# Binary stage: pairs of sign blocks are added on VectorE, a few signs move there, and the lists are new

## The chip, the cores and the metric

The kernel runs on one core of one Trainium2 chip. The metric is the device time of one execution in microseconds (us). Before the change three runs took 692.03, 692.06 and 700.5 us; the median is 692.06 us.

## The reference, cut to what matters

The program takes 32 sequences of 128 tokens through an embedding and four layers, each an attention-like part and a feed-forward part. The change lies in the last part, a feed-forward layer with binary weights that every token chooses for itself:

```
gate = sigmoid(x @ proj_w.T + proj_b) > 0.5      # 8 gates for each token
w    = einsum('be,eio->bio', gate, weight)       # 64 x 64 weights for each token
y    = einsum('bi,bio->bo', sign(x), sign(w)) * scale
h    = h + y
```

So for each token 64 x 64 sums over its open gates are formed, only their signs are kept (+1, 0 or -1), and these are added up with the signs of x over the 64 inputs i.

## The kernel before, in words

**Units.** The 32 sequences are four units (0 to 3) of eight. A unit is two lanes of 512 tokens (four sequences each) and has its own buffers, its own semaphores and its own two PSUM banks b0 and b1, so that units only compete for engines.

**Lists.** The order of the work on each engine is written out by hand: `TURNS` holds a string for each engine, and a digit in it stands for the next step of that unit (s, t and b are set-up work). Each engine carries out its instructions in the order of its list, and an instruction that waits holds up everything behind it on that engine. The stages before the binary one are long chains through all engines; each unit passes them in order, and the units are staggered, so unit 0 reaches the binary stage first and unit 3 last.

**The binary stage of a unit** has 16 groups (8 groups of inputs by 2 lanes) of four blocks, 64 blocks in all; a block is two inputs i with their 64 outputs o, for one lane's 512 tokens. A group runs like this:

- TensorE spreads the signs of x with a matmul into b0 (spots3, L1029).
- VectorE multiplies b0 with the gates and writes the votes xs (L1503, 128x512).
- Four times: TensorE multiplies xs with w3z into b0 (L1040, fp32r, 512 columns); ScalarE takes the sign of b0 into one of eight slots of sg, in bf16 (L715); and TensorE adds the slot into b1 with sum3 (L1018, bf16, 512 columns, in `add_up`), which it keeps one block behind.

Each unit has the one bank b0 for all this: the next matmul into it waits for the sign of the last block (semaphore s_made), so the steps of one unit follow each other. A sign waits until the sum matmul that read its slot eight blocks ago is done (sum_made). After 64 blocks ScalarE scales b1 (L718), TensorE turns it back (L807), VectorE adds it to h (L1315), and SyncE stores the unit.

Just before the stage VectorE makes a unit's gates (L1495, twice). The constants sel1, sum3 and spots3 arrive with the DMA of `binary` and are turned to bf16 by ScalarE in its set-up work (L576, L580).

Of the kernel before, what the change touches and what calls it, by code (L numbers as in the profile page):

```python
# [22 lines left out]
BLOCKS = E3 // 2  # L23
SUMS = 8
# [22 lines left out]
        "st000001111100001001010100100101010100101010210222201010210210210203121212123333121212123331231222332323"  # L47
        "3232323232323232323323333333330000000001111111112222222223333333330123"
    ),
    "POOL": (  # L50
        "sttttttttt0ttt1tttttttttttttt0ttt23123000000111101121222230233332301000030010111211112322222333030202330"
        "0331110111222222333333"
    ),
# [7 lines left out]
    "PE": (  # L61
        "sbbbbbbbbbbbbbbbbbbbbbbbbbbbbbbbtbbbbbbb0bbb01bb0101bbbbbbbb1bbb0bb000101111t22012tt03003030020130010110"
        "02011002012200101100101100301100103213020101300101100201121002201322102130021210210012201102112212112233"
        "33102031203212103212131323032312321332232332232033223203321302131230132203233201302302302302130301133030"
        "03303013323231231021011011201301311321312230101201212123223322222223021301301323323323323302103103010023"
        "02300231013001310033113011101202211011033232122010212020220010020010032203002300231003003103300123001002"
        "11300311021100311002001301102110311001100001001101120011300112100311020113011001100310021100223221102211"
        "00220011200122003112203221100223110021130022133002233011223300112233001213001122331002233110223311002233"
        "11020311002213300221133022113300221133200113220013322003322011332211332001132200113322100332211332200332"
        "11032211003322001133221003322110023311022311002233001133221003322110023311022311002233001133221003322110"  # L70
        "23311032211332211332213322113321132211332211332213322113321132211332213322133223323223322332233223323223"
        "3223322332233232233223322332332333333333333333333"
    ),
    "DVE": (
        "s000sss011101100222020011033301310012000000000000001300000101111111111111111111111tttttttttttttttttttttt"
        "ttt0t0tt0tttttt20210332022102310210330221030122022221022102221022230122220132032101303333333330130333102"
        "31033332103210201201201201201210200102102030030310231201202310031020301230003200032131121320312103213121"
# [19 lines left out]
def columns(widths):  # L97
    at, out = 0, {}
    for name, width in widths:
# [26 lines left out]

CBIN = columns([("sel1", LANES * E1), ("sum3", LANES * P),
                ("spots3", LANES * D), ("own3", E3)])
CSEL = columns([("sel1", LANES * MT * P), ("sum3", LANES * P),
                ("spots3", LANES * GROUPS * P)])  # L130


def tower(nc, ids, emb_w, logs, wa, wb, wc, wd, wup, wrow, binary, ballots, out):
# [6 lines left out]
    with ExitStack() as ctx:  # L140
# [248 lines left out]
        with nc.Block() as block:  # L389
# [333 lines left out]
            def _(pe):  # L723
# [28 lines left out]
                def program(u):  # L752
# [93 lines left out]
                    for i in range(LANES * E0):  # L846
                        e, l = divmod(i, LANES)
                        yield
                        if i:
                            pe.wait_ge(hid_gated[u], HG_M0 + i - 1)  # L850
# [776 lines left out]
```

## Time and profile before

| what | us |
|---|---|
| median of three runs | 692.06 |
| the profiled execution, its own time | 693.0 |
| its span, first to last instruction | 691.2 |
| PE busy in the span | 584.9 |
| VectorE (DVE) busy | 487.5 |
| ScalarE (ACT) busy | 304.9 |
| GpSimd (POOL) busy | 183.6 |

The profile is one execution. The own time is 1.8 us over the span, and the median lies 0.94 us below the own time. Busy shares over the whole span mix stages with different limits; the units' gates (L1495) begin at 483.3 us for unit 0 and at 566.7 us for unit 3, so the binary stage fills the last 200 us, at first beside the earlier stages of the other units and from 568 us alone. A matmul's duration in the profile overlaps the next one's, so PE's busy time says less than the number of matmuls in a stretch.

### The profile page before, as it was taken

The page shows a single profiled execution, that of the slowest core. Times are in us where ns is not written, and L with a number is a line of the kernel's source. Part 1 is how long each engine was busy: PE and PEld are TensorE (multiplying, and loading weights), DVE is VectorE, ACT ScalarE, POOL GpSimd, SP SyncE. Part 2 cuts the span into 40 slices and gives each one's busy share as a digit, 9 for nine tenths or more (in the row PEclk, how much of TensorE's full clock was granted, in tenths as well). Part 3 has the DMA queues.
Part 4 walks back from the last instruction along what each step waited for, and adds up shares of the span by engine and source line. Part 5 has one row for each costly group of instructions (what it writes and reads, how often), then busy time and mean ns, then how long its engine had stood idle before and what let it go on. Part 6 is the DMA issues. An engine that isn't in the chain of part 4 may idle for free.

```text
span 691.2 us, 8576 instructions
## 1 busy us (share of the span) xinstructions
PE 584.9 (85%) x3086; PEld 328.2 (47%) x3086; DVE 487.5 (71%) x921; ACT 304.9 (44%) x529; POOL 183.6 (27%) x146
## 2 busy tenths in 40 slices
PE   6783529999999999988888875777899999999995
PEld 5562316444345355455744543444545554445431
DVE  0548689997778987988688899898988853323320
ACT  0311231110011123353446654314576689999872
POOL 6784000000220411442326243734132410000000
PEclk9996669999999999999699988756999999999995
DMA  8310314689854542100000122102130000000001
GB/s 206 115 23 1 93 40 134 207 202 294 240 192 138 174 131 77 46 2 1 1 1 0 41 84 79 46 0 76 51 123 1 1 1 0 1 0 16 16 1 30
DMA packets 30778, 49.86 MB, mean 72 GB/s; under 512 B 8400, under 2 KB 8656, under 8 KB 30736
## 3 DMA queue, kind: packets, MB, share of 16 engines
q1 hardware_dynamic: 29136, 46.82, 22.5%
q10 hardware_dynamic: 576, 1.45, 0.9%
q0 software_dynamic: 1024, 1.05, 0.7%
q8 instruction: 24, 0.39, 0.2%
q14 instruction: 18, 0.15, 0.1%
HBM read 47.86 MB, written 1.44 MB: 71 GB/s over the span
## 4 chain that ended last, share of the span: by engine, by line
PE 48%; DVE 29%; issue 8%; POOL 7%; ACT 5%; DMA 2%; DVEq 0%; ACTq 0%
PE ps L1040 9%; PE ps L779 7%; PE ps L1018 7%; PE ps L772 5%; PE ps L773 3%; DVE hid L1301 3%; POOL sq L445 3%; POOL inv_std L478 3%; PE ps L894 3%; DVE total L1196 2%; DVE xn L1199 2%; DVE xs L1233 2%; PE ps L767 2%; PE ps L1029 2%; DVE var L1205 2%
## 5 line engine op out<-in xcount | busy, mean ns | idle before, releaser
L715 ACT ACTIVATE hid<-ps 128x512 bf16<-128x512 f32 x256 | 135.5, 624 | 32.9 <-PE ps L1040 30.9
L478 POOL TENSOR_TENSOR inv_std<-var,neg_half 128x8 f32<-128x8 f32 x44 | 75.8, 1724 | 185.1 <-DVE var L1205 184.8
L1040 PE MATMUL ps<-xs,w3z 128*128 128x512 f32 x256 | 117.5, 523 | 5.9 <-ACT hid L715 4.6
L772 PE MATMUL ps<-xs,up_hi 128*128 128x512 f32 x192 | 95.6, 498 | 22.5 <-DVE hid L1301 14.2
L1018 PE MATMUL ps<-hid,kbin 128*128 128x512 bf16 x256 | 100.0, 393 | 0.2 <-ACT hid L715 0.2
L1503 DVE TENSOR_TENSOR xs<-ps,big_a 128x512 fp32r<-128x512 f32 x64 | 43.4, 688 | 74.5 <-PE ps L1029 74.4
L772 PEld LDWEIGHTS ps<-xs,up_hi 128*128 128x128 f32 x192 | 37.4, 195 | 89.1 <-issue 36.3
L773 PE MATMUL ps<-xs,up_lo 128*128 128x512 f32 x192 | 78.2, 407 | 0.0
L624 ACT ACTIVATE hid<-ps,kd 128x512 f32<-128x512 f32 x64 | 43.9, 687 | 71.1 <-PE ps L913 40.9
L779 PE MATMUL ps<-hid,kb 128*64 128x512 f32 x256 | 67.5, 622 | 0.0
L1040 PEld LDWEIGHTS ps<-xs,w3z 128*128 128x128 f32 x256 | 49.1, 193 | 35.1 <-ACT hid L715 20.0
L596 ACT ACTIVATE sq<-xn 128x512 f32<-128x512 f32 x44 | 27.7, 630 | 63.1 <-DVE xn L1199 63.0
L1301 DVE SCALAR_TENSOR_TENSOR hid<-ps,floor,big_a 128x512 f32<-128x512 f32 x64 | 47.2, 744 | 5.5 <-PE ps L773 5.1
L767 PE MATMUL ps<-ka,xn 128*128 128x128 f32 x144 | 26.6, 319 | 27.3 <-DVE xn L1211 26.3
L1018 PEld LDWEIGHTS ps<-hid,kbin 128*128 128x128 bf16 x256 | 24.8, 97 | 45.5 <-issue 34.8
L779 PE MATMUL ps<-hid,kd 128*64 128x512 f32 x128 | 37.9, 674 | 8.5 <-DVE hid L1310 7.7
L773 PEld LDWEIGHTS ps<-xs,up_lo 128*128 128x128 f32 x192 | 37.7, 196 | 4.4 <-issue 1.9
L1211 DVE TENSOR_TENSOR xn<-xn,inv_std 128x512 f32<-128x512 f32 x36 | 28.0, 779 | 14.0 <-POOL inv_std L478 13.7
L767 PEld LDWEIGHTS ps<-ka,xn 128*128 128x128 f32 x144 | 19.9, 166 | 37.5 <-DVE xn L1211 28.9
L445 POOL DMA_INDIRECT sq<-emb_w,ids_sb x32 | 33.2, 1038 | 11.1 <-issue 9.2
L1205 DVE TENSOR_REDUCE var<-sq 128x8 f32<-128x520 f32 x44 | 30.1, 687 | 4.3 <-ACT sq L596 3.7
L607 ACT ACTIVATE xs<-ps 64x512 fp32r<-64x512 f32 x32 | 18.9, 591 | 27.6 <-PE ps L767 27.2
(254 smaller groups left out, 990.2 us busy)
## 6 DMA issues: line engine op xcount, KB each, us to landing
big_a<-gates_out SPq DMA_DIRECT2D x64, 256.0 KB, 3.8
fm<-gates_out SPq DMA_DIRECT2D x32, 256.0 KB, 3.9
xT<-gates_out SPq DMA_DIRECT2D x32, 256.0 KB, 3.8
big_a<-gates_out SPq DMA_DIRECT2D x32, 128.0 KB, 2.9
fm<-gates_out SPq DMA_DIRECT2D x16, 128.0 KB, 2.9
xT<-gates_out SPq DMA_DIRECT2D x16, 128.0 KB, 3.0
hid<-wup SPq DMA_DIRECT2D x4, 391.0 KB, 13.0
out<-h SPq DMA_DIRECT2D x4, 256.0 KB, 2.6
```

The lines of the kernel that those rows point to most:

```text
L445: pool.indirect_dma_start(y[u][:, j, :], None, emb_w, bass.IndirectOffsetOnAxis(ap=ids_sb[:, SEQS * u + j:SEQS * u + j + 1].bitcast(U32), ...
L478: G.tensor_tensor(inv_std[u][:, :], var[u][:, :], neg_half[:, :], ALU.pow).then_inc(norm_rstd[u], 1)
L624: act.activation(hid[u][:, i % LANES, m % RING, :], b0, func, bias=bias).then_inc(hid_made[u], 1)
L715: act.activation(sg[u][:, n % SUMS, :], b0, ACT.Sign).then_inc(s_made[u], 1)
L767: last = pe.transpose(b0[:, tile(t)], pair(xn[u], t), ident)
L772: pe.matmul(b0, up_hi[:, a:a + P], xs[u][:, l, :], start=True, stop=False)
L773: return pe.matmul(b0, up_lo[:, a:a + P], xs[u][:, l, :], start=False, stop=(name != "w1_1"))
L779: last = pe.matmul(ps[u][half(l), 1, :], weights, hid[u][:, l, m % RING, :], start=False, stop=stop)
L1018: pe.matmul(b1, chosen("sum3", n // BLOCKS % LANES, 0), sg[u][:, n % SUMS, :], start=(n == 0), stop=(n == LANES * GROUPS * BLOCKS - 1)).th ...
L1040: pe.matmul(b0, w3z[:, j, 2 * b:2 * (b + 1), :].rearrange("p i o -> p (i o)"), xs[u][:, l, :], start=True, stop=True).then_inc(w_made[u], 1)
L1205: V.tensor_reduce(var[u][:, :], sq[u][:, :, :], X, ALU.add).then_inc(norm_step[u], 1)
L1301: V.scalar_tensor_tensor(hid[u][:, l, e % RING, :], b0, floor0[:, e:e + 1], slots[u][i % SLOTS], ALU.max, ALU.mult).then_inc(hid_gated[u], 1)
```

## The change

Three things change in the binary stage, and with them the lists of all engines.

1. VectorE adds the signs of two blocks (2p and 2p+1) of a unit in place in sg (`paired`, bf16, 128x512), and one sum matmul takes the pair: 32 for a unit in place of 64. The sum matmuls wait for the addition (hid_ready, the renamed hid_gated, counts on) and come later behind their blocks: pair 2k-2 after the spots matmul of group k, pair 2k-1 after its second block.
2. Of every 16 blocks the last two (`shared`) have their signs made by VectorE (`clipped`): min and max clip b0 to ±2^-126, and the pair's sum matmul uses tiny3, which is sum3 times 2^126. ScalarE makes 56 signs of a unit in place of 64, VectorE 8.
3. tiny3 is a new constant: 256 more columns in the DMA of `binary`, and one more copy to bf16 on ScalarE in the set-up.

The new lists have 32 turns fewer for each unit on PE, 8 fewer on ACT, 40 more on DVE. They are also ordered anew from the early stages on. Counted in them (on ACT a unit's first 57 turns are earlier stages, the last one is L718; on DVE the first 180 are earlier stages):

| turns of the binary stage | before | after |
|---|---|---|
| ACT: signs of units 0, 1, 2 ahead of unit 3's first sign | 35, 24, 9 | 28, 20, 3 |
| ACT: signs of units 1, 2, 3 done at unit 0's last turn | 54, 40, 32 | 52, 35, 32 |
| ACT: signs of units 2, 3 done at unit 1's last turn | 51, 42 | 42, 39 |
| ACT: signs of unit 3 done at unit 2's last turn | 56 of 64 | 56 of 56 |
| DVE: turns of units 0, 1, 2 ahead of unit 3's first votes | 9, 6, 3 | 24, 18, 2 |

The turns of the last row are all votes before; after they are 8, 6 and 1 votes, 25 additions and 4 clips.

```diff
 BLOCKS = E3 // 2
+PAIRS = LANES * D // 4
+TINY = 2.0 ** -126
 SUMS = 8
...
     "ACT": (
-        "sss01000111203001010111222ttt333222323323300000001010011101010010201120002012023110310202131132131220133"
-        "10101231022233222021223001321332132032133301103020302302313010120110320331001112231312313202112200220302"
-        "02032013023031012303022013013101030013110102030110120123301011010010212210230102012332102101023023123012"
-        "30101230231231023101023021321302130120320321321301201320321320312103201320321031210230132032103121023013"
-        "203210310213213232131213213232131213213213232323232323232323232323232333333333"
+        "sss01000111203001011011222ttt333222333232300010011001100011120012130030020002302113013212011330021122131"
+        "10331110202232210232132031230031233233232120333110000212301203131201001301201212003133112113220223300323"
+        "22301203203011323030200111012320101011033011110000112000022301010101332021021321313232120123103213203210"
+        "21303032032011010310320121201201332312312012031032032132102303023023101013013022102102113321321320123132"
+        "3123122332321333222233232322332323223323233323"
     ),
...
-CBIN = columns([("sel1", LANES * E1), ("sum3", LANES * P),
+CBIN = columns([("sel1", LANES * E1), ("sum3", LANES * P), ("tiny3", LANES * P),
                 ("spots3", LANES * D), ("own3", E3)])
-CSEL = columns([("sel1", LANES * MT * P), ("sum3", LANES * P),
+CSEL = columns([("sel1", LANES * MT * P), ("sum3", LANES * P), ("tiny3", LANES * P),
                 ("spots3", LANES * GROUPS * P)])
...
+        HR_M0, HR_M2, HR_M3 = 1, 1 + LANES * E0, 1 + LANES * (E0 + MT)
...
+
+        def shared(n):
+            return n % 16 >= 14
...
-                    for name, each in (("sel1", F1), ("sum3", 1)):
+                    for name, each in (("sel1", F1), ("sum3", 1), ("tiny3", 1)):
...
                     for n in range(GROUPS * LANES * BLOCKS):
+                        if shared(n):
+                            continue
                         yield
                         act.wait_ge(w_made[u], n + 1)
                         if n >= SUMS:
-                            act.wait_ge(sum_made[u], n - SUMS + 1)
+                            act.wait_ge(sum_made[u], (n - SUMS) // 2 + 1)
                         act.activation(sg[u][:, n % SUMS, :], b0, ACT.Sign).then_inc(s_made[u], 1)
                     yield
-                    act.wait_ge(sum_made[u], LANES * GROUPS * BLOCKS)
+                    act.wait_ge(sum_made[u], PAIRS)
...
-                    def add_up(n):
-                        yield
-                        pe.wait_ge(s_made[u], n + 1)
-                        pe.matmul(b1, chosen("sum3", n // BLOCKS % LANES, 0), sg[u][:, n % SUMS, :],
-                                  start=(n == 0), stop=(n == LANES * GROUPS * BLOCKS - 1)).then_inc(sum_made[u], 1)
-
-                    n = 0
-                    for j in range(GROUPS):
-                        for l in lanes:
+                    def add_up(p):
+                        yield
+                        pe.wait_ge(hid_ready[u], HR_M3 + p)
+                        pe.matmul(b1, chosen("tiny3" if shared(2 * p) else "sum3", 2 * p // BLOCKS % LANES, 0), sg[u][:, 2 * p % SUMS, :],
+                                  start=(p == 0), stop=(p == PAIRS - 1)).then_inc(sum_made[u], 1)
+
+                    for n in range(LANES * GROUPS * BLOCKS):
+                        j, l, b = n // (LANES * BLOCKS), n // BLOCKS % LANES, n % BLOCKS
+                        if b == 0:
                             yield
                             if n:
                                 pe.wait_ge(s_made[u], n)
                             else:
                                 pe.wait_ge(dve_step[u], DV_G3B)
                             pe.matmul(b0, chosen("spots3", l, j), sx[u], start=True, stop=True).then_inc(rep_made[u], 1)
-                            if n:
-                                yield from add_up(n - 1)
-                            for b in range(BLOCKS):
-                                yield
-                                if u == 0 and n == 0:
-                                    pe.wait_ge(w3_ready, 1)
-                                if b == 0:
-                                    pe.wait_ge(u_made[u], LANES * j + l + 1)
-                                else:
-                                    pe.wait_ge(s_made[u], n)
-                                pe.matmul(b0, w3z[:, j, 2 * b:2 * (b + 1), :].rearrange("p i o -> p (i o)"),
-                                          xs[u][:, l, :], start=True, stop=True).then_inc(w_made[u], 1)
-                                if b:
-                                    yield from add_up(n - 1)
-                                n += 1
-                    yield from add_up(n - 1)
+                            if n >= BLOCKS:
+                                yield from add_up(n // 2 - 2)
+                        yield
+                        if u == 0 and n == 0:
+                            pe.wait_ge(w3_ready, 1)
+                        if b == 0:
+                            pe.wait_ge(u_made[u], n // BLOCKS + 1)
+                        else:
+                            pe.wait_ge(s_made[u], n)
+                        pe.matmul(b0, w3z[:, j, 2 * b:2 * (b + 1), :].rearrange("p i o -> p (i o)"),
+                                  xs[u][:, l, :], start=True, stop=True).then_inc(w_made[u], 1)
+                        if b == 1 and n >= BLOCKS:
+                            yield from add_up((n - 3) // 2)
+                    yield from add_up(PAIRS - 2)
+                    yield from add_up(PAIRS - 1)
                     yield from turn_back(AC_F3)
...
-                    for j in range(GROUPS):
-                        for l in lanes:
-                            yield
-                            if j == 0:
-                                dve.wait_ge(dve_step[u], (DV_G3A, DV_G3B)[l])
-                            dve.wait_ge(rep_made[u], LANES * j + l + 1)
-                            V.tensor_tensor(xs[u][:, l, :], b0, big_a[u][:, l, :], ALU.mult).then_inc(u_made[u], 1)
+                    def spread_votes(k):
+                        l = k % LANES
+                        yield
+                        if k < LANES:
+                            dve.wait_ge(dve_step[u], (DV_G3A, DV_G3B)[l])
+                        dve.wait_ge(rep_made[u], k + 1)
+                        V.tensor_tensor(xs[u][:, l, :], b0, big_a[u][:, l, :], ALU.mult).then_inc(u_made[u], 1)
+
+                    def clipped(n):
+                        yield
+                        dve.wait_ge(w_made[u], n + 1)
+                        if n >= SUMS:
+                            dve.wait_ge(sum_made[u], (n - SUMS) // 2 + 1)
+                        V.tensor_scalar(sg[u][:, n % SUMS, :], b0, TINY, -TINY, ALU.min, ALU.max).then_inc(s_made[u], 1)
+
+                    def paired(p):
+                        yield
+                        dve.wait_ge(s_made[u], 2 * p + 2)
+                        to = sg[u][:, 2 * p % SUMS, :]
+                        V.tensor_tensor(to, to, sg[u][:, (2 * p + 1) % SUMS, :], ALU.add).then_inc(hid_ready[u], 1)
+
+                    yield from spread_votes(0)
+                    for k in range(LANES * GROUPS):
+                        yield from paired(2 * k)
+                        for n in range(BLOCKS * k, BLOCKS * (k + 1)):
+                            if shared(n):
+                                yield from clipped(n)
+                        if k + 1 < LANES * GROUPS:
+                            yield from spread_votes(k + 1)
+                        yield from paired(2 * k + 1)
                     yield from add_turned(PE_T3, b0, H_OUT)
...
         "sum3": np.concatenate([row[:, None] + D * l == i[None, :] for l in range(LANES)], 1),
```

## Rows read from the trace of the kernel before

**Rows 1.** The page, busy tenths in 40 slices of 17.3 us, clock in tenths.

```profile
PE   6783529999999999988888875777899999999995
...
DVE  0548689997778987988688899898988853323320
...
PEclk9996669999999999999699988756999999999995
```

**Rows 2.** Windows: stretch, length; busy of PE, PEld, DVE, ACT, POOL; PEclk, DMA share, GB/s.

```profile
440.00:460.00 20.00, 11.48 (x46) 8.06 (x46) 19.64 (x37) 4.81 (x8) 8.44 (x6) 0.68 0.03 13
485.20:566.70 81.50, 75.70 (x354) 41.00 (x352) 64.35 (x101) 54.49 (x96) 24.07 (x15) 1.00 0.11 34
570.50:633.40 62.90, 62.90 (x275) 30.48 (x273) 20.25 (x30) 60.98 (x123) 0.00 (x0) 1.00 0.00 1
651.10:671.20 20.10, 19.38 (x65) 8.13 (x64) 4.64 (x7) 16.24 (x30) 0.00 (x0) 1.00 0.05 14
671.20:691.20 20.00, 11.68 (x27) 4.26 (x27) 2.77 (x4) 6.12 (x11) 0.00 (x0) 0.62 0.10 26
```

**Rows 3.** The chain of waits from 545 us to the end, shares by line.

```profile
by line: PE ps L1040 38.3%; PE ps L1018 30.5%; PE ps L1029 8.0%; ACT hid L715 6.4%; issue 1.9%; PE ps L807 1.8%; DVE hid L1480 1.6%; DVE xs L1503 1.3%; POOL hid L541 1.2%; DVE big_a L1477 0.9%; DVE big_a L1472 0.8%; DVE hid L1472 0.8%; PE p
```

**Rows 4.** Windows of the signs alone (L715): ACT busy; PEclk, DMA share, GB/s.

```profile
485.20:570.50 85.30, 37.49 (x68) 1.00 0.11 33
570.50:633.40 62.90, 60.98 (x123) 1.00 0.00 1
```

**Rows 5.** Timeline of ScalarE: start, length, line, tiles, count, idle before.

```profile
585.71 8.43 ACT L715 ACTIVATE hid<-ps 128x512 bf16<-128x512 f32 x17 [0.28 <-PE ps L1040]
...
633.43 0.85 ACT L718 ACTIVATE fm<-ps,kd 128x512 f32<-128x512 f32 x1
...
651.11 0.75 ACT L718 ACTIVATE fm<-ps,kd 128x512 f32<-128x512 f32 x1
...
660.59 4.79 ACT L715 ACTIVATE hid<-ps 128x512 bf16<-128x512 f32 x8 [1.15 <-PE ps L1040]
666.50 4.78 ACT L715 ACTIVATE hid<-ps 128x512 bf16<-128x512 f32 x8 [1.13 <-PE ps L1040]
...
679.78 0.60 ACT L715 ACTIVATE hid<-ps 128x512 bf16<-128x512 f32 x1 [2.28 <-PE ps L1040]
681.26 0.60 ACT L715 ACTIVATE hid<-ps 128x512 bf16<-128x512 f32 x1 [0.88 <-PE ps L1040]
...
685.52 0.69 ACT L718 ACTIVATE fm<-ps,kd 128x512 f32<-128x512 f32 x1 [0.70 <-PE ps L1018]
```

**Rows 6.** Waits of VectorE, 485 to 570 us: total us, times, longest.

```profile
DVE h L1489 <- PE ps L1003: 5.1, 3, 2.3
DVE xn L1211 <- POOL inv_std L478: 3.7, 5, 1.8
```

**Rows 7.** Groups of VectorE by form: count, busy us, mean ns, idle before.

```profile
L1503 DVE TENSOR_TENSOR xs<-ps,big_a 128x512 fp32r<-128x512 f32 x64 | 43.4, 688 | 74.5 <-PE ps L1029 74.4
...
L1495 DVE TENSOR_SCALAR big_a<-ps,kd 128x512 f32<-128x512 f32 x8 | 5.7, 744 | 2.2 <-PE ps L1012 2.2
...
L1477 DVE TENSOR_TENSOR big_a<-big_a,hid 128x512 f32<-128x512 f32 x8 | 5.5, 682 | 0.0
...
L1254 DVE TENSOR_TENSOR fm<-fm,gs 128x256 f32<-128x256 f32 x4 | 1.7, 422 | 0.1
```

**Rows 8.** Timeline of VectorE, 540 to 570 us.

```profile
545.98 0.68 DVE L1503 TENSOR_TENSOR xs<-ps,big_a 128x512 fp32r<-128x512 f32 x1
546.57 0.68 DVE L1477 TENSOR_TENSOR big_a<-big_a,hid 128x512 f32<-128x512 f32 x1
...
566.71 1.41 DVE L1495 TENSOR_SCALAR big_a<-ps,kd 128x512 f32<-128x512 f32 x2 [2.17 <-PE ps L1012]
```

**Rows 9.** Instructions that touch the tile kbin: ns least, median, most, times, forms.

```profile
L576 ACT ACTIVATE kbin<-hid x2: 402/720/1039, 99.8 to 100.8; 128x1024 bf16<-128x1024 f32 x1, 128x256 bf16<-128x256 f32 x1
```

**Rows 10.** DMA issues: count, KB each, median us to landing.

```profile
hid<-binary SPq DMA_DIRECT2D x1, 228.0 KB, 17.5
```

More of the change, by code:

```diff
@@ L65 @@
[L65 to L69, printed above, removed]
@@ new lines @@
+        "22111333333121220203202332302323232232332233231023123231223323123023230223230322132332233232303230130130"
+        "10000000020201213213130113120301101121021213110331201210232222232132231233103323002333332223312032011300"
+        "32002130123100130001101011210112203110330101221223310322132022033023022033013230023103003100100110120011"
+        "10120110012013001030213001111020101030100111300010021100201001101021300112032100231103213022130011232213"
+        "32011230012233120322113210332113002210330013201312201332001120100312203311203122001132012001332203110323"
@@ L82 @@
-        "22231220223233123023133223033331323303333213033231023102310231023120312031203123012312312323233233"
+        "s000sss011101100222020011033301310010000000010000001230001100011111111111111111111tttttttttttttttttttttt"
+        "tt202tt0tttttt0tt212012031320130230130221031220322101322013201223012323012320323310132323012302132032310"
+        "13333033101010101202212010103333120221020010130303003120201213210310231123102310232103203213023000230100"
+        "23120323012311023210321321100000132132131023013012322121332323221321313211311320132000222032322233333232"
@@ new lines @@
+        "32223000320332200301011001203122203232233111231333311011011031010000001110010020221210012303310300000003"
+        "12221000000211232311231121321121313213101312103310131111300222210302103232120302013032130312231002312220"
+        "23213021202130232013232032301303232312321323230103013313031321012112213100302312310231233002312120123300"
+        "21312203120302132302021302123023013303213123020121302133001132023120101332300102231100233122031123300112"
+        "10213122001323022113300123300231201302013320211302031312021311002233021223100312310303210210321330221132"
@@ L83 @@
+        "31132121322132322333233223233223233223223232332333"
     ),
@@ L317, in tower @@
         rep_made = signal("rep_made")
-        hid_gated = signal("hid_gated")
+        hid_ready = signal("hid_ready")
         down_done = signal("down_done")
@@ L357, in norm_at @@
             return NORM_N * ln + part
-        GATE_DMAS = {HG_M0: 1, HG_M2: 2}
+        GATE_DMAS = {HR_M0: 1, HR_M2: 2}
         def gate_landed(first, i):
-            earlier = 16 * LANES * E0 // SLOTS if first == HG_M2 else 0
+            earlier = 16 * LANES * E0 // SLOTS if first == HR_M2 else 0
             return earlier + 16 * GATE_DMAS[first] * (i // SLOTS + 1)
+        def shared(n):
+            return n % 16 >= 14
         def half(l):
@@ L418, in spread_gates @@
                         if i >= SLOTS:
-                            sp.wait_ge(hid_gated[u], first + i - SLOTS)
+                            sp.wait_ge(hid_ready[u], first + i - SLOTS)
                         n = P // per
@@ L427, in program @@
                     for i in range(LANES * E0):
-                        yield from spread_gates(HG_M0, i, 0, i // LANES, 1)
+                        yield from spread_gates(HR_M0, i, 0, i // LANES, 1)
                     yield from save_gates(AC_G2, 1, E2)
                     for i in range(LANES * MT):
-                        yield from spread_gates(HG_M2, i, 1, 2 * (i // LANES), 2)
+                        yield from spread_gates(HR_M2, i, 1, 2 * (i // LANES), 2)
                     yield
@@ L485, in shift @@
                             for slot in range(SLOTS):
-                                pool.wait_ge(gate_in[u][slot], gate_landed(HG_M0, LANES * E0 - SLOTS + slot))
+                                pool.wait_ge(gate_in[u][slot], gate_landed(HR_M0, LANES * E0 - SLOTS + slot))
                         if u == 0:
@@ L1601, in laid_out @@
         "sum3": np.concatenate([row[:, None] + D * l == i[None, :] for l in range(LANES)], 1),
+        "tiny3": np.concatenate([row[:, None] + D * l == i[None, :] for l in range(LANES)], 1) / TINY,
         "spots3": both(row[:, None] == j[None, :]),
```

43 lines of the change are left out of this document (17 added, 26 removed).

## The prediction

> **What bounds the kernel now.** I read the page's 40 slices first, then windows over the last 200 us, the chain of waits from 545 us on, and the units' marks on ScalarE. In the slices VectorE stands at 8 to 9 tenths up to slice 32 and at 2 to 3 tenths from there on, while PE stays at 9 to the end [rows 1]. So two regimes meet at about 568 us, where unit 3 enters the binary stage (its gates start at 566.71) [rows 8].
>
> Before that, from 485.2 to 566.7 us, VectorE is busy 64.35 of 81.5 us [rows 2]; its 17.15 idle us are mostly waits of one unit's chain for PE or POOL [rows 6]. Unit 3 gets to its binary stage when VectorE has worked off the earlier stages.
>
> After it, from 570.5 to 633.4 us, all four units are in the binary stage. PE runs 275 matmuls in 62.9 us without idle time, 0.229 us each [rows 2]. A group has 9 of them (one spots, four w3z, four sums): 2.06 us, or 0.515 us for a block; the lists have 122 signs in this stretch, and 62.9/122 is the same 0.516. The chain of waits says it too: from 545 us on the sum matmuls are 30.5% and the w3z matmuls 38.3%, the signs 6.4% [rows 3]. ScalarE is close behind: its signs are busy 60.98 us [rows 4], but overlap; in a stretch without idle time 17 take 8.43 us, so (8.43 - 0.60)/16 = 0.49 us from start to start [rows 5].
>
> When unit 0 (633.43) and unit 1 are done, nothing is full. Two units then need 5.91 us for a group of each (660.59 to 666.50) [rows 5], 1.48 us for a block of a unit: matmul, sign, matmul, through the one bank b0.
>
> **The change part by part**, as four terms: unit 3's first sign, the stretch of four units, the tail behind unit 0's last sign, and what lies around the span.
>
> *Sum matmuls.* 128 of 256 go. In the stretch of four units a group has 7 matmuls, 7 x 0.229 = 1.60 us. PE is then no longer what is late: ScalarE is next.
>
> *Signs moved.* ScalarE makes 3.5 signs a group, 3.5 x 0.49 = 1.71 us.
>
> *Work added to VectorE.* For each group: votes 0.688 us as before, two additions, half a clip. The clip reads PSUM and has 512 elements with two scalar steps, as the gates of L1495: 744 ns [rows 7]. No row shows an addition of two bf16 tiles. The nearest rows are an f32 one of the same bytes (128x256, 422 ns) and one of the same elements (128x512, 682 ns) [rows 7]. I take 0.42, the row of equal bytes, since the operation, SBUF on both sides and the bytes per partition are the same; 0.68 is the other end. The Trainium skill, page "VectorE: DVE Perf Modes", section "The perf-mode tier table (the rule you actually need)", says that an operation of two tensors runs at twice the rate if both are bf16 in SBUF; the page's formula for f32, (N + 151)/0.96 ns, would with half the cycles give an estimate of 424 ns. Its f32 value of 691 ns agrees with the 682 ns here, no run here shows the bf16 one, and by this rule the other end would drop out and the sum stay as it is.
>
> A group then costs VectorE 0.688 + 0.844 + 0.372 = 1.90 us by durations. Instructions that wait for nothing start 0.59 us apart at 0.68 us duration (545.98, 546.57) [rows 8], so some 0.09 less each: 1.59 us. VectorE becomes as full as ScalarE.
>
> *Term 1, unit 3's first sign.* Now it comes at about 570.5 us. Ahead of unit 3's first votes the new list has 25 additions and 4 clips more and 3 votes fewer: 25 x 0.422 + 4 x 0.744 - 3 x 0.688 = 11.5 us more for VectorE, against 17.15 us of gaps. On the other side the new lists put 51 signs (58 blocks) ahead of unit 3 where there were 68, so ten blocks less of PE's work. Bounds: 5 us earlier (ten blocks x 0.515, all additions in gaps) and 11.5 later (none in gaps). I take 4 later: the additions are bound to signs and fit the gaps only in part.
>
> *Term 2, four units.* From unit 3's first sign to unit 0's last turn the lists have 175 - 51 = 124 signs of ScalarE, 124/0.875 = 142 blocks, 35.4 groups. ScalarE: 124 x 0.49 = 60.8 us. VectorE: 35.4 x 1.59 to 35.4 x 1.90 = 56 to 67 us. PE: 35.4 x 1.60 = 57 us. I take 62 (now 62.9, for 122 blocks). So this stretch does not get shorter; it does twenty blocks more.
>
> *Term 3, the tail.* Now 57.8 us (633.4 to 691.2), with 32 signs of unit 3 ahead; then 24 signs, 27.4 blocks. While unit 1 ends, unit 3 has 7 signs, 8 blocks at 1.6 us (between 1.48 and the present 10 signs in 17.7 us, 633.43 to 651.11) [rows 5] = 12.8. Then 17 signs, 19.4 blocks x 1.48 = 28.7, since two units are bound by their own round trips and not by an engine. Then the last sum, 0.70, and from L718 to the end 5.7 [rows 5]. The last pair is made by a clip and an addition: 0.14 + 0.42 more. Sum 48.5; bounds 47.6 and 49.9.
>
> *New waits.* A sum matmul waits for an addition; behind it PE's queue holds the matmuls of all units. It stands two blocks behind the signs that it needs, 2.4 us at two units' pace, so an addition has to be that late before PE stops. On VectorE an addition waits for the second sign of its pair, and another unit's votes may stand behind it; I let this into term 2's upper half. ScalarE's wait for a free slot looks back eight blocks and stays met.
>
> *Set-up.* 256 more columns of `binary`: 131 KB more on a transfer of 228 KB that takes 17.5 us to land [rows 10], and one copy like that of sum3, 402 ns at about 100 us [rows 9]. I cost both at nothing: the transfer shares the first 20 us with six others and the constants are copied 80 us later; without that cover it would be about a microsecond. SP and POOL issue what they did before, in another order; the early stages' new order is in term 1's bounds.
>
> Sum: 570.5 + 4 + 62 + 48.5 = 685.0 us of span, against 691.2. The own time is 1.8 more, 686.8; the median of the runs lies 0.94 below the profiled time, so I forecast **686 us**.
>
> **The rivals.**
>
> A, *the gaps take it all.* The additions fill VectorE's 17.15 us, the ten postponed blocks bring unit 3 in 5 us earlier, and ScalarE runs at its own pace: 570.5 - 5 + 60.8 + 47.6 = 673.9, so 675 us. For it: the gaps are larger than the added work. Against it: they come from chains that a list does not shorten.
>
> B, *VectorE's queue is the new bound.* All 11.5 us come before unit 3, and the four units go at VectorE's durations: 570.5 + 11.5 + 67 + 49.9 = 699, so 700 us. The same time comes out if the order of the lists and not PE set the 0.515 us (142 x 0.515 = 73): then the change doesn't do what it says, 697 us. For it: VectorE is busy at 79% before 566.7. Against it: PE's 275 matmuls leave no idle time.
>
> C, *the tail at half clock.* With two units PE had 65 matmuls in 20.1 us at a granted clock of 1.00 (2.4 GHz); in the last 20 us, with one unit and 27 matmuls, it was 0.62, and from 440 to 460 us, with 46, it was 0.68 [rows 2]. Two units would now issue 65 x 7/9 = 51. At half clock (1.2 GHz) a block takes 1.48 us (679.78 to 681.26), against 2 x (4.79 - 0.60)/7 = 1.20 within a group now [rows 5]: 19.4 x 0.28 = 5.4 us, so 691 us. The Trainium skill, "TensorE: Matmul & The Clock Gate", Part 1, says that the slow clock is the default and activity releases it; that speaks against taking matmuls away, and the fall at the end of this trace agrees.
>
> D, *the bf16 addition costs as many elements, 0.68 us.* Then a group costs VectorE 0.688 + 1.364 + 0.372 = 2.42 us, and four units take 35.4 x 2.42 = 85.8 us; ahead of unit 3 there are 18 us more, half of it in gaps: 570.5 + 9 + 85.8 + 48.5 = 713.8, so 715 us. It decides from an addition of 0.50 us on, where a group reaches the present 2.06 us. For it: the row of equal elements. Against it: the row of equal bytes.
>
> **How the numbers follow.** The forecast (678 to 694) gets 0.42, A (668 to 678) 0.24, B (694 to 705) 0.12, C 0.08, D (706 to 725) 0.14. Two per cent of 692.06 is 13.8 us, about what can be told from no change here: faster is below 678.2, slower above 705.9. So faster 0.24 (A), same 0.62 (forecast, B, C), slower 0.14 (D). The range leaves out D and the lower quarter of A: 672 to 705 us.
>
> **What would show it.** Additions (in `paired`) near 0.42 us and clips near 0.74; in the stretch of four units PE with gaps, signs 0.49 us apart on ScalarE, VectorE at 90% or more; unit 3's gates between 562 and 578 us; L718 of units 2 and 3 within some 4 us of each other, with a granted clock of 1.00 until then. I am wrong if additions take 0.5 us or more, if unit 3's gates come after 580 us, or if PE sits before sum matmuls waiting for VectorE.

## The result, and the profile after

The changed kernel takes **706.32 us** (median of four runs, 703.84 to 708.73) against 693.07, the median of four runs of the kernel before: a ratio of 1.0168, 95% interval 1.0087 to 1.0248. A second measurement gave 707.45 us and 1.0149, interval 1.0087 to 1.0212. Forecast were 686 us in a range of 672 to 705. So the change makes the kernel 1.5 to 1.7% slower, where I expected no difference or a little gain; both intervals lie above 1 and reach past 1.02. One thing is needed to read the numbers below: a kernel's runs spread (59 further ones of the kernel before lay between 690.0 and 707.0 us at mean granted clocks of 0.912 to 0.885, so the 692.06 that I started from is near the lower end), a ratio leaves out the runs over 1.5% above the quickest of their kernel, and the profiles of three experiments (paired sums in the old order, half signs, no clips) are of such runs.

The profiled execution of the changed kernel has a span of 705.0 us and an own time of 706.85. Three rows of its 40 slices (17.6 us each), beside [rows 1]:

```profile
PE   7684649999889999899599668557987889999985
...
DVE  0548788985589789876977996998788987888755
...
PEclk9995569999999999998799989875997899999999
```

From 440 us on VectorE now stays at 7 to 9 tenths until the last two slices, where before it fell to 2 or 3 some 120 us ahead of the end; PE has 7s and 8s from 511 to 581 us, just before all four units are in the binary stage, where it had 9s. The three stretches of the prediction, and the last 40 us of the four-unit one that the experiments are compared on (busy of PE, PEld, DVE, ACT, POOL; clock, DMA share, GB/s), beside [rows 2]:

```profile
485.20:581.20 96.00, 81.65 (x320) 45.64 (x325) 82.36 (x133) 48.84 (x85) 24.97 (x16) 0.87 0.14 45
585.00:655.20 70.20, 67.33 (x239) 32.17 (x245) 57.11 (x122) 63.06 (x123) 0.00 (x0) 1.00 0.00 1
600.00:640.00 40.00, 38.15 (x139) 18.73 (x141) 34.22 (x73) 35.86 (x70) 0.00 (x0) 1.00 0.00 1
655.20:705.00 49.80, 38.63 (x120) 15.53 (x120) 30.10 (x59) 29.70 (x54) 0.00 (x0) 0.97 0.08 22
```

The marks that bound them: the gates (L1502, that was L1495) of units 0 and 3 on VectorE and the units' last turn (L726, that was L718) on ScalarE, beside [rows 5, 8]. Between two of them stand two groups of the two-unit tail:

```profile
504.88 1.41 DVE L1502 TENSOR_SCALAR big_a<-ps,kd 128x512 f32<-128x512 f32 x2
...
581.16 1.41 DVE L1502 TENSOR_SCALAR big_a<-ps,kd 128x512 f32<-128x512 f32 x2 [0.38 <-PE ps L1022]
```

```profile
584.40 3.26 ACT L723 ACTIVATE hid<-ps 128x512 bf16<-128x512 f32 x6 [0.26 <-PE ps L1047]
...
655.22 0.76 ACT L726 ACTIVATE fm<-ps,kd 128x512 f32<-128x512 f32 x1
...
667.32 0.69 ACT L726 ACTIVATE fm<-ps,kd 128x512 f32<-128x512 f32 x1
677.93 3.47 ACT L723 ACTIVATE hid<-ps 128x512 bf16<-128x512 f32 x6 [0.58 <-PE ps L1047]
683.84 3.47 ACT L723 ACTIVATE hid<-ps 128x512 bf16<-128x512 f32 x6 [0.59 <-PE ps L1047]
...
696.17 0.68 ACT L726 ACTIVATE fm<-ps,kd 128x512 f32<-128x512 f32 x1
699.83 0.69 ACT L726 ACTIVATE fm<-ps,kd 128x512 f32<-128x512 f32 x1 [2.98 <-PE ps L1026]
```

With unit 3's first sign taken at 585 us, as the prediction takes it 4 us behind the gates, the three terms are 585, 70.2 and 49.8 us. The forecast was 574.5, 62 and 48.5: 10.5, 8.2 and 1.3 us short, 20.0 in all. The new operations by themselves cost what was said (count, busy us, mean ns, idle before):

```profile
L1523 DVE TENSOR_TENSOR hid<-hid 128x512 bf16<-128x512 bf16 x128 | 53.6, 436 | 12.5 <-ACT hid L723 11.9
...
L1517 DVE TENSOR_SCALAR hid<-ps 128x512 bf16<-128x512 f32 x32 | 21.9, 685 | 2.7 <-PE ps L1047 2.0
```

### The profile page after: what moved, and what is told of

Its sections match the earlier page's. It is cut to its first block, busy times and chain, and to the rows that moved or that the text cites. A ratio compares the mean times of both kernels' runs of the same rounds, so it can differ in the third digit from the quotient of the medians.

```text
span 705.0 us, 8426 instructions
## 1 busy us (share of the span) xinstructions
PE 587.1 (83%) x2939; PEld 325.5 (46%) x2958; DVE 552.3 (78%) x1081; ACT 284.7 (40%) x494; POOL 184.3 (26%) x146
## 4 chain that ended last, share of the span: by engine, by line
PE 54%; DVE 24%; ACT 7%; POOL 6%; issue 6%; DMA 2%; another core or an unknown queue 1%; DVEq 0%; ACTq 0%; POOLq 0%
PE ps L787 10%; PE ps L1047 9%; PE ps L780 7%; PE ps L781 5%; ACT hid L723 4%; POOL sq L451 3%; PE ps L1026 3%; POOL inv_std L484 2%; PE ps L902 2%; PE ps L1037 2%; DVE hid L1308 2%; PE ps L775 2%; DVE xn L1206 2%; DVE total L1203 2%; DMA sq<-emb_w,ids_sb 1%
## 5 line engine op out<-in xcount | busy, mean ns | idle before, releaser
L723 ACT ACTIVATE hid<-ps 128x512 bf16<-128x512 f32 x224 | 120.2, 612 | 47.7 <-PE ps L1047 45.0
L1047 PE MATMUL ps<-xs,w3z 128*128 128x512 f32 x256 | 112.9, 493 | 13.6 <-ACT hid L723 10.8
L780 PE MATMUL ps<-xs,up_hi 128*128 128x512 f32 x192 | 98.4, 512 | 19.6 <-DVE hid L1308 15.0
L1047 PEld LDWEIGHTS ps<-xs,w3z 128*128 128x128 f32 x256 | 47.2, 190 | 64.5 <-ACT hid L723 47.1
L787 PE MATMUL ps<-hid,kb 128*64 128x512 f32 x256 | 69.0, 623 | 0.4 <-DVE hid L1308 0.4
L1523 DVE TENSOR_TENSOR hid<-hid 128x512 bf16<-128x512 bf16 x128 | 53.6, 436 | 12.5 <-ACT hid L723 11.9
L775 PE MATMUL ps<-ka,xn 128*128 128x128 f32 x144 | 28.7, 336 | 25.8 <-DVE xn L1218 24.8
L1026 PE MATMUL ps<-hid,kbin 128*128 128x512 bf16 x120 | 46.3, 393 | 2.7 <-DVE hid L1523 2.5
L787 PE MATMUL ps<-hid,kd 128*64 128x512 f32 x128 | 36.5, 656 | 7.9 <-DVE hid L1317 6.8
L775 PEld LDWEIGHTS ps<-ka,xn 128*128 128x128 f32 x144 | 20.9, 171 | 35.9 <-DVE xn L1218 28.6
L1218 DVE TENSOR_TENSOR xn<-xn,inv_std 128x512 f32<-128x512 f32 x36 | 25.5, 712 | 10.6 <-POOL inv_std L484 10.3
```

The costliest lines, as they stand in the source:

```text
L723: act.activation(sg[u][:, n % SUMS, :], b0, ACT.Sign).then_inc(s_made[u], 1)
L775: last = pe.transpose(b0[:, tile(t)], pair(xn[u], t), ident)
L780: pe.matmul(b0, up_hi[:, a:a + P], xs[u][:, l, :], start=True, stop=False)
L787: last = pe.matmul(ps[u][half(l), 1, :], weights, hid[u][:, l, m % RING, :], start=False, stop=stop)
L1026: pe.matmul(b1, chosen("tiny3" if shared(2 * p) else "sum3", 2 * p // BLOCKS % LANES, 0), sg[u][:, 2 * p % SUMS, :], start=(p == 0), stop= ...
L1047: pe.matmul(b0, w3z[:, j, 2 * b:2 * (b + 1), :].rearrange("p i o -> p (i o)"), xs[u][:, l, :], start=True, stop=True).then_inc(w_made[u], 1)
```

## The experiments

Two questions stood: why unit 3 comes in 14.5 us later, and why four units hardly go faster although PE lost two of nine matmuls in each group.

**Early stages alone.** In both kernels the loops over the blocks become `range(0)` and their turns leave the lists (the second edit below is of the new kernel alone):

```
-                    for n in range(GROUPS * LANES * BLOCKS):
+                    for n in range(0):
...
-                    act.wait_ge(sum_made[u], PAIRS)
+                    act.wait_ge(dve_step[u], DV_G3B)
```

> The kernel before without its blocks: no votes, no w3z matmuls, no signs of blocks, no sums; the turns of these are taken out of the lists, everything else stays in its order. It leaves that part of the computation out. It is the yardstick for the next kernel. Unit 3's gates came at 566.7 us with 11.6 us of VectorE's votes ahead of them; without these I expect them at 558 us (between 555 and 566), under every theory.

> The changed kernel without its blocks in the same way: the same work as the kernel with the blocks taken out of the old lists, in the new order. Theory (the new order of the stages ahead of the blocks costs 8 to 10 us by itself: in the changed kernel VectorE has 152.4 us of that work left at 400 us, 142.1 before): unit 3's gates 8 to 10 us later than with the old order, and the whole time as much longer. Rival (the order is as good, and the loss is VectorE's additions and clips ahead of unit 3): equal within 2 us.

Measured: 581.58 us (578.21 to 586.26) with the old order, 577.91 (574.32 to 581.96) with the new one. The gates of the four units on VectorE, old order first, new order second:

```profile
482.52 0.74 DVE L1486 TENSOR_SCALAR big_a<-ps,kd 128x512 f32<-128x512 f32 x1
...
509.64 1.40 DVE L1486 TENSOR_SCALAR big_a<-ps,kd 128x512 f32<-128x512 f32 x2
542.76 1.41 DVE L1486 TENSOR_SCALAR big_a<-ps,kd 128x512 f32<-128x512 f32 x2
567.77 1.41 DVE L1486 TENSOR_SCALAR big_a<-ps,kd 128x512 f32<-128x512 f32 x2 [3.96 <-PE ps L1004]
```

```profile
498.99 1.41 DVE L1491 TENSOR_SCALAR big_a<-ps,kd 128x512 f32<-128x512 f32 x2
513.45 0.74 DVE L1491 TENSOR_SCALAR big_a<-ps,kd 128x512 f32<-128x512 f32 x1
...
557.74 1.41 DVE L1491 TENSOR_SCALAR big_a<-ps,kd 128x512 f32<-128x512 f32 x2 [0.43 <-PE ps L1011]
563.72 1.41 DVE L1491 TENSOR_SCALAR big_a<-ps,kd 128x512 f32<-128x512 f32 x2 [3.96 <-PE ps L1011]
```

My theory fell: the new order by itself is not 8 to 10 us slower (3.7 less, with overlapping ranges), and unit 3's gates come 4.1 us earlier. But it brings unit 0 16 and unit 2 15 us later than the old one. My guess of 558 us for the old order missed too: without the blocks unit 3's gates are not earlier than in the kernel before (566.71) [rows 8]. That is a net result: the granted clock from 450 us on was 0.70 without the blocks and 0.88 with them (0.68 and 0.82 in the new order, rows below), so what blocks cost and what the clock gives back are not told apart.

What the blocks cost VectorE is read from windows that go from 450 us to unit 3's gates: the old order alone, the kernel before (and its votes, L1503, alone), the new order alone, the changed kernel.

```profile
450.00:567.80 117.80, 79.37 (x306) 49.52 (x302) 85.77 (x145) 35.38 (x55) 37.53 (x23) 0.70 0.11 37
```

```profile
450.00:566.70 116.70, 101.98 (x445) 58.21 (x445) 96.57 (x163) 66.22 (x114) 36.41 (x23) 0.88 0.12 37
```

```profile
450.00:566.70 116.70, 11.62 (x17) 0.88 0.12 37
```

```profile
450.00:563.70 113.70, 83.85 (x322) 55.66 (x318) 89.27 (x152) 31.69 (x52) 36.85 (x24) 0.68 0.11 38
```

```profile
450.00:581.20 131.20, 103.48 (x416) 61.95 (x419) 116.24 (x201) 59.66 (x102) 40.62 (x26) 0.82 0.10 33
```

Length less VectorE's busy time (the third one with a count behind it) is its idle time: 32.0, 20.1, 24.4 and 15.0 us. Before, the 17 votes in the window are 11.62 us, and the idle time fell by 11.9: as much as the votes take. After, 15 votes, 4 clips and 24 additions are 25.15 us, and the idle time fell by only 9.4; the gates moved by 17.5.

Not all of the 17.5 is the blocks'. Up to unit 0's gates the two kernels of the new order carry out the same early instructions in the same order on PE, VectorE and ScalarE, and no block is issued yet; still these gates come at 498.99 us in the one and at 504.88 in the changed kernel, 5.9 us later. How much of that reaches unit 3 isn't shown.

**VectorE's part.** Additions of 64 columns:

```
-V.tensor_tensor(to, to, sg[u][:, (2 * p + 1) % SUMS, :], ALU.add)...
+V.tensor_tensor(to[:, 0:64], to[:, 0:64], sg[u][:, (2 * p + 1) % SUMS, 0:64], ALU.add)...
```

> The changed kernel with additions of 64 of the 512 columns (it leaves the other columns' additions out), same lists. By the gap between the 128x512 clip and smaller steps of the same page an addition falls from 0.44 to an estimated 0.15 us, 37 us of VectorE in all, 7 us of it ahead of unit 3. Theory (order of the early stages, and lists and round trips in the stretch of four units, not VectorE's time): unit 3's gates within 3 us of the changed kernel's 581, the whole 0 to 5 us shorter than its 706. Rival (VectorE is the bound): gates 7 us earlier, the stretch of four units 70 to 62, the whole 13 us or more shorter.

Measured: 702.85 us, 3.5 less than the changed kernel, as the theory had it (0 to 5); ratio to the kernel before 1.0078 (1.0036 to 1.0120); an addition 196 ns (not 0.15 us). Unit 3's gates came at 576.47 us, 4.7 earlier than in the changed kernel, between the theory's 3 and the rival's 7. But unit 0's, ahead of any block, were already 1.8 earlier (503.09), and the next kernel, with whole additions, has unit 3's at 573.52. So one profile each doesn't show that VectorE's time sets unit 3's entry. In the four-unit stretch VectorE fell from 34.22 to 24.62 us of 40, and the signs stayed at 70: there its time is not the bound.

```profile
576.47 1.41 DVE L1502 TENSOR_SCALAR big_a<-ps,kd 128x512 f32<-128x512 f32 x2 [0.85 <-PE ps L1022]
```

```profile
600.00:640.00 40.00, 38.25 (x142) 18.27 (x141) 24.62 (x71) 36.06 (x70) 0.00 (x0) 1.00 0.00 1
```

**PE's part.** Each pair's sum matmul issued twice:

```
+for i in range(2):
     last = pe.matmul(b1, ..., start=(p + i == 0), stop=(p + i == PAIRS))
```

> The changed kernel with each pair's sum matmul issued twice (the sums come out doubled), same lists: PE has the 128 matmuls again that the change took away. Theory (PE is not what sets the changed kernel's pace: its lists and round trips do): 0 to 8 us longer than the changed kernel. Rival (PE still sets the pace wherever four units run, each matmul is worth its 0.229 us): 71 matmuls x 0.229 = 16 us more in the stretch of four units, 20 us or more in all.

Measured: 714.8 us, 8.5 more than the changed kernel, just past the theory's 8 and far from the rival's 20; ratio 1.0263 (1.0162 to 1.0365). 61 signs between 600 and 640 us, that is 61/0.875 = 69.7 blocks, 0.574 us each, against 0.500 (70/0.875 = 80 blocks in 40 us). So 0.074 of the added 0.229/2 = 0.115 us a block is felt: PE is not idle enough to take them, yet not the only limit.

```profile
573.52 1.41 DVE L1504 TENSOR_SCALAR big_a<-ps,kd 128x512 f32<-128x512 f32 x2 [0.59 <-PE ps L1022]
```

```profile
600.00:640.00 40.00, 38.88 (x161) 19.39 (x160) 29.39 (x63) 32.31 (x61) 0.00 (x0) 1.00 0.00 1
```

**Order and pairs apart.** Four kernels whose lists come from one rule, so that only the early order, the pairs (with their clips) and where the rule then puts the blocks differ (one line of ScalarE's list, changed kernel and paired kernel of the new order; the others differ likewise).

```
-        "22301203203011323030200111012320101011033011110000112000022301010101332021021321313232120123103213203210"
+        "22312323000011323030201011023210010331111111201022313322121321301320321023123103123020231231031231203311"
```

> The changed kernel's instructions, new lists by one rule: the stages ahead of the blocks stand in the order of the kernel before, and a turn of the blocks goes in only where an engine has no earlier turn ready, the unit that is furthest behind first. Four kernels by this rule: single or paired sums, old or new order of the early stages. Theory L (the places that the changed kernel's lists give the blocks' turns on VectorE ahead of unit 3 cost the 11 to 14 us): all four have unit 3's gates at 562 to 571 us, and the paired ones are 5 to 15 us shorter than the changed kernel. Theory P (the pairs themselves: additions and clips find no gap): the paired ones' gates 8 us or more after the single ones', and their time longer. Theory O (the new order leaves no gaps for blocks): both kernels of the new order have their gates 8 us or more later than both of the old. Here: L 691 to 701, P over 703, O 691 to 701.

> The same rule, paired sums with the new order of the early stages: the changed kernel with nothing but other places for the blocks' turns. L: unit 3's gates 564 to 570 (581 in the changed kernel), the whole 691 to 701. P: gates at 575 or later, over 703. O: the same as P here.

> The same rule, single sums with the old order of the early stages: the kernel before with nothing but other places for the blocks' turns. Gates at 566 to 570 under all three; the whole within 6 us of the kernel before. L: the paired kernel of the old order is the faster of the two by up to 8 us, since its tail has fewer steps; P: it is slower by 5 us or more.

> The same rule, single sums with the new order of the early stages. L and P: unit 3's gates at 562 to 567 (the early stages alone brought them at 563.7), the whole 2 to 5 us under the single kernel of the old order. O: gates 8 us or more later than with the old order, the whole as much longer.

| ratio to the kernel before (95%); median of all runs, us | single sums | paired sums |
|---|---|---|
| old early order | 0.9944 (0.9893 to 0.9994); 690.51 | 0.9972 (0.9915 to 1.0029); 701.75 |
| new early order | 1.0139 (1.0102 to 1.0176); 702.56 | 1.0226 (1.0167 to 1.0284); 709.45 |

The new early order costs 2.0% with single sums and 2.5% with pairs, with intervals apart; that is the rival O in its time, though not in its mark, since unit 3's gates came at 577.96 us with the old order (single) and at 576.97 and 574.79 with the new one (single, paired). (The old order with pairs has 584.34, in one of the three profiles set apart above.)

```profile
577.96 1.41 DVE L1495 TENSOR_SCALAR big_a<-ps,kd 128x512 f32<-128x512 f32 x2 [1.27 <-PE ps L1012]
```

```profile
576.97 1.41 DVE L1495 TENSOR_SCALAR big_a<-ps,kd 128x512 f32<-128x512 f32 x2 [2.31 <-PE ps L1012]
```

```profile
574.79 1.41 DVE L1502 TENSOR_SCALAR big_a<-ps,kd 128x512 f32<-128x512 f32 x2
```

By the ratios the pairs cost 0.3% (old) and 0.9% (new), with overlapping intervals, so theory P is not shown; the medians of all runs lie further apart. Theory L failed: no kernel had the gates by 571. One reading is that the new order takes room for blocks before unit 3 comes. By 575 us VectorE had done 21 of the 64 groups' votes before the change and 12 after; 15 and 12 in the old order by the rule (single, paired), 11 and 10 in the new:

```profile
450.00:575.00 125.00, 10.14 (x15) 0.80 0.10 35
```

```profile
450.00:575.00 125.00, 7.52 (x11) 0.80 0.11 36
```

(votes alone; single sums, old order, then new.) Four groups are 16 blocks, at 0.52 us 8.3 us; the two profiled spans differ by 8.4 (695.7 and 704.1). The count doesn't order all kernels, though: from the kernel before to the single one of the old order it falls by six groups, 12.5 us, and the spans differ by 4.5. So the order's cost is shown, and the way in which it costs is not.

**The pace of four units.** Sums and additions on half the columns, then the signs too:

```
-pe.matmul(b1, chosen(...), sg[u][:, 2 * p % SUMS, :], ...)
+pe.matmul(b1[:, 0:256], chosen(...), sg[u][:, 2 * p % SUMS, 0:256], ...)
...
-act.activation(sg[u][:, n % SUMS, :], b0, ACT.Sign)
+act.activation(sg[u][:, n % SUMS, 0:256], b0[:, 0:256], ACT.Sign)
```

> The changed kernel with additions and sum matmuls on 256 of the 512 columns (the other half of the sums is left out), same lists. The question is the pace of the stretch of four units: in the changed kernel 70 signs of ScalarE, 80 blocks, between 600 and 640 us, 0.50 us for a block. Additions and sums are work beside the chain of a block (matmul, sign, matmul); with less of it PE and VectorE both have more room. Theory C (four units that each go through votes, matmul, sign in turn are a closed loop, and the loop sets the pace): 0.47 to 0.50 us for a block, the whole 0 to 6 us shorter than the changed kernel. Rival E (the sum of PE's matmuls still sets the pace): a group has two sum matmuls, each 0.11 us shorter, so 0.23 us less for a group and 0.44 us for a block, and the stretch 8 us shorter.

> As the last one, and the signs of the blocks also on 256 of the 512 columns (the other half is left out), same lists. A sign should fall from 0.60 to an estimated 0.40 us. Theory C: each of four blocks of a unit's round is 0.2 us shorter, a round of 7.9 us by 0.7, and ScalarE is less full: 0.40 to 0.45 us a block, the whole 10 us or more shorter than with whole signs. Rival (ScalarE is not in it; PE or VectorE sets the pace): within 3 us of the last one.

Signs between 600 and 640 us: the changed kernel, then half sums, then half signs too.

```profile
L723 ACT ACTIVATE hid<-ps 128x512 bf16<-128x512 f32 x70 | 36.5, 615 | 4.1 <-PE ps L1047 3.1
...
L1047 PEld LDWEIGHTS ps<-xs,w3z 128*128 128x128 f32 x82 | 15.0, 189 | 13.5 <-ACT hid L723 8.5 <-DVE xs L1510 2.2 <-DVE hid L1517 0.5
```

```profile
L723 ACT ACTIVATE hid<-ps 128x512 bf16<-128x512 f32 x73 | 37.3, 648 | 3.1 <-PE ps L1047 2.6
```

```profile
L723 ACT ACTIVATE hid<-ps 128x256 bf16<-128x256 f32 x79 | 27.0, 382 | 13.3 <-PE ps L1047 12.9
```

Half sums: 73/0.875 = 83.4 blocks, 0.479 us each, as theory C had it (not 0.44). A sign more or less is 0.007 us, and two profiles of the changed kernel have 70 and 71. Half signs: 90.3 blocks, 0.443, as C had it too. The totals: 710.81 us (ratio 1.0219, 1.0143 to 1.0295) and 686.02 (0.9832, 0.9754 to 0.9910). The first is a miss in the other direction, 4 us longer with less work. All four runs of it had a mean granted clock of 0.884 to 0.887, the changed kernel's ten 0.898 to 0.912. While units 2 and 3 end their early stages, its granted clock was 0.54 (most of it at 1.2 GHz) where the changed kernel had 0.91, and unit 3's gates came at 586.2 us. The kernel with half signs took 680.75 to 686.23 us in three of its four runs, at 0.899 to 0.905, so half sums alone are not shown to lower the clock. Half sums first, then the changed kernel:

```profile
560.00:580.00 20.00, 17.44 (x55) 10.72 (x55) 12.74 (x23) 7.11 (x13) 3.98 (x3) 0.54 0.00 0
```

```profile
560.00:580.00 20.00, 16.91 (x68) 8.80 (x68) 17.61 (x31) 11.89 (x22) 4.65 (x3) 0.91 0.00 0
```

**Clips.** Pairs without clips, old order, lists by the same rule:

```
-            return n % 16 >= 14
+            return False
```

> Pairs without clips: all signs on ScalarE, each pair added on VectorE, one sum matmul for a pair; lists by the same rule as the four kernels before, old order of the early stages. It tells what the moved signs are worth, beside the paired kernel with clips (691 to 706) and the single one (689 to 700). If ScalarE's 0.49 us for a sign bounds the four units, the clips gave 0.07 us a block, and this kernel is up to 8 us slower than the one with clips; if the clips only loaded VectorE, it is 0 to 6 us faster than that one, between it and the single one.

Measured: a ratio of 1.0023 (0.9971 to 1.0076), beside 0.9972 with clips: no difference that can be told. The pace is 80 signs, 80 blocks in 40 us, 0.500 us, with ScalarE full; with clips and the same rule it was 71/0.875 = 81 blocks, and in the changed kernel 80.

```profile
600.00:640.00 40.00, 39.82 (x140) 18.58 (x140) 27.35 (x61) 39.28 (x80) 0.00 (x0) 1.00 0.00 1
```

**The changed kernel again**, with no edit.

> The changed kernel unchanged, beside more runs of the kernel before, which went from 690 to 707 us beside the last experiments where I had started from 692. Expected 704 to 709 as it was, 1.0 to 1.5% over the kernel before; under the paired kernel of the same early order with other places (707 to 712), if the places of the blocks' turns are not what costs; over it by 5 us or more if they are.

Measured: 707.45 us, ratio 1.0149 (1.0087 to 1.0212), under the paired kernel of the same order by the rule (1.0226) with overlapping intervals. So its places for the blocks' turns are not shown to be worse than others with that order. The one version with the whole computation whose interval lies under the kernel before, by a hair, is the single-sum kernel with the old order and the rule's places, 0.9944: the pairs are not part of it.

## Why the prediction was wrong

**Term 1 failed, by 10.5 us.** It said "I take 4 later: the additions are bound to signs and fit the gaps only in part", with 11.5 as the late end; measured are 14.5. In the term's own pieces, from the windows that begin at 450 us, before any block in either kernel: VectorE has 25.15 - 11.62 = 13.5 us more of blocks (11.5 said); of the earlier stages it still has 116.24 - 25.15 = 91.1 us ahead of unit 3 where it had 96.57 - 11.62 = 85.0, 6.1 more (put at nothing, since "the early stages' new order is in term 1's bounds"); and the gaps gave back 20.1 - 15.0 = 5.1 us (7.5 said). The misses of 2.0, 6.1 and 2.4 us are the 10.5. So the largest was to count no work for the new order, and the next to set the added work against the gaps of the *old* order. Without blocks the new order has 3.5 us more of early work in that window (89.27 against 85.77) and fewer gaps (24.4 us against 32.0), and lets units 0 and 2 in 16 and 15 us later. The marks say 14.5 = -4.1 (new order alone) + 17.5 (blocks in it) + 1.1 (blocks in the old order made it 1.1 shorter); beside the 17.5, unit 0's gates were already 5.9 later before the first block, so part of this term may be the execution and not the lists. What the order costs in the whole is better read from the four kernels: 2.0 to 2.5%, the size of the changed kernel's loss, but not by later gates.

**Term 2 failed, by 8.2 us.** It said "PE is then no longer what is late: ScalarE is next", at 3.5 signs of 0.49 us a group, and took 62 us for 142 blocks, 0.437 us each; measured is 0.50. ScalarE's own limit was right: without clips it is full at 0.500 us for a sign. But 0.500 is only 0.015 under the old 0.515, so everything hung on the clips, and they bought nothing: with them ScalarE is idle 4.1 us of 40, waiting for w3z matmuls, whose weight loads wait for signs (8.5 us) and votes (2.2). No engine is full: PE has 139 x 0.229 = 31.8 us of 40, ScalarE 35.9, VectorE 34.2. Yet PE is still most of what is late: from 585 to 655 us the changed kernel's chain of waits is in PE's lines for 79%, and in the signs for 15.3.

```profile
by line: PE ps L1047 50.9%; PE ps L1026 17.7%; ACT hid L723 15.3%; PE ps L1037 10.8%; issue 5.1%; DVE hid L1517 1.0%; ACTq L722 0.1%
```

Each unit goes through one bank, matmul, sign, matmul, and four such rounds pass through PE and ScalarE in a written order. A clip of 685 ns does not shorten a round that had a sign of 612 ns; a sign of 382 ns does, but it also takes ScalarE's signs from 36.5 to 27.0 us of 40, so that run doesn't part the round from the engine. Taking most of VectorE's additions away (64 columns) left the pace as it was; half additions and half sums, the latter PE's, took it from 0.500 to 0.479. That the rounds set the pace, and no single engine, is the reading that fits these runs; it was not measured by itself, and no order of turns with whole signs that comes near to 0.44 was found.

**Term 3 held** (49.8; 48.5, bounds 47.6 to 49.9): two groups of two units are again 5.91 us apart (677.93, 683.84), and 0.97 of the clock was granted, so rival C did not come.

**Rivals.** D fell with the addition's 436 ns. The Trainium skill, "VectorE: DVE Perf Modes", section "The perf-mode tier table (the rule you actually need)", was right for it: by its rule the estimate was 424 ns. A fell at the gates. B was nearest: its first half (all the work comes before unit 3) happened and more, its second half (VectorE's durations bound the four units) did not. What came in its place is near B's other case, in which the order of the lists and not PE sets the pace: 73 us was said for it, 70.2 measured. The range missed because the prediction priced the late unit 3 and that case one at a time: 570.5 + 11.5 + 73 + 49.9 = 704.9 us of span together, and 705.0 was measured; that it comes so near is luck, since 14.5 and 70.2 miss their terms in opposite ways. Of the marks I named, additions near 0.42 us, gaps on PE and units 2 and 3 ending 3.7 us apart came true, the clips were a little cheaper (0.685 for 0.74), VectorE stood at 81% instead of 90, signs started 40/70 = 0.57 us apart on ScalarE instead of 0.49, and "if unit 3's gates come after 580 us" is the mark by which I said I would be wrong.

## What to carry to other kernels

An engine that shows no idle time is worth relieving only by as much as the next limit lies below it: look for that limit in the loop (here one bank for each unit, matmul and sign in turn) as well as in the engines' busy time, and ask whether the moved step shortens the loop. Work given to an engine with gaps is free only in the gaps of the *new* order; count them up to the mark that matters. When a change brings new lists with it, run the new order with the old work, and the other way round, before the cause is sought in the instructions.

## What the runs showed of the hardware

- The bf16 addition from SBUF took 196, 295 and 436 ns on average for 64, 256 and 512 columns: about 0.54 ns a column on some 160 ns.
- The same early instructions in the same order ran at different granted clocks: from 320 to 340 us 0.88 in the new order without blocks and 0.62 in the second profile of the changed kernel, before any block is issued in either. PE did 102 and 86 matmuls in it.

```profile
320.00:340.00 20.00, 16.58 (x102) 11.41 (x100) 15.90 (x32) 7.66 (x13) 3.27 (x2) 0.88 0.00 1
```

```profile
320.00:340.00 20.00, 20.00 (x86) 15.00 (x86) 10.31 (x18) 5.21 (x9) 1.64 (x1) 0.62 0.00 1
```

- Less PE work went with a lower clock: with half sums the clock from 560 to 580 us was 0.54 with 55 matmuls, and unit 3 came 5 us later than with whole ones, where it was 0.91 with 68. The Trainium skill, "TensorE: Matmul & The Clock Gate", Part 1, says that the slow clock is the default and activity releases the fast one; these two windows agree with it. Whether the half sums are the cause is not shown, and how much of the changed kernel's own loss is clock was not measured apart.
